# Latent attention of a decoder kernel: queries, scores and outputs from plain float32 products to three rounded products

### Which function is being tuned?

```python
q_hk = (hidden_q @ Wq.T).reshape(b, s, H, K)                 # b=4, s=256, H=16, K=128
q_big = jnp.einsum('bshk,hkq->bshq', q_hk, w_kc_q)
kv_rope = kv_c * cos[None] + _rotate_half(kv_c) * sin[None]  # 256 x 64
q_r = jnp.einsum('bshq,hqr->bhsr', q_big, W_qr)
k_r = jnp.einsum('bld,hdr->bhlr', kv_rope, W_kr)
attn = jax.nn.softmax(jnp.einsum('bhsr,bhlr->bhsl', q_r, k_r), axis=-1)
ctx_c = jnp.einsum('bhsl,bld->bhsd', attn, kv_rope)
ctx_lat = jnp.einsum('bhsd,hkd->bshk', ctx_c, w_kc_kv)
out = ctx_lat.reshape(b, s, H * K) @ Wo.T
x = _layernorm(x + out)                                      # then eight experts
```

### What was edited?

Queries, scores and outputs of the latent attention are each formed from three float32r products: low by high, high by low, high by high. For this the layer input, the context, the queries and the mixed contexts are each split in two: ScalarE copies the high (rounded) part from PSUM, and VectorE then subtracts it from the same bank for the low part. GpSimd splits `WC` in four pieces between divisions of the self-attention, and `WE` in four pieces at the start of the latent attention. The mix is done for two pairs at once, every second turn. The outputs of two pairs (a group) are added up as soon as its contexts are there, where they waited for the whole batch before; no outputs but those of the last group stand behind the loop. In the last turns of the self-attention ScalarE makes its copies ahead of the exponentials, and the context turn and the queries change their turns by one; in the latent attention the context copies stand behind the exponentials of their turn. Normalisations, expert weights and the gate's inputs move to other turns.

```diff
-QUERY_STEPS = {4: (0, 1), 5: (2, 3), 6: (4, 5), 7: (6, 7)}
+QUERY_STEPS = {5: (0, 1), 6: (2, 3), 7: (4, 5), 8: (6, 7)}
...
             def latent_queries(b, m, b_):
                 if m == 0:
+                    pe.wait_ge(wc_split, 1)
                     pe.wait_ge(xt_ready, 8 + 2 * (b // 2 + 1))
                 ps = claim(b_, (qc_done, 8 * b + m + 1))
-                for c in range(2):
-                    last = pe.matmul(ps[:, 0:S], WC[:, c, m * P:(m + 1) * P], XT[:, c, b * S:(b + 1) * S],
-                                     start=(c == 0), stop=(c == 1))
+                p, o = b // 2, b % 2 * S
+                products = [(w_, x_, c) for c in range(2) for w_, x_ in
+                            ((wc_lo, x_hi[p]), (wc_hi, x_lo[p]), (wc_hi, x_hi[p]))]
+                for i, (w_, x_, c) in enumerate(products):
+                    last = pe.matmul(ps[:, 0:S], w_[:, c, m * P:(m + 1) * P], x_[:, c, o:o + S],
+                                     start=(i == 0), stop=(i == 5))
                 last.then_inc(qc_ps, 1)
...
+                    products = ((qc_lo, kvt_hi), (qc_hi, KVT), (qc_hi, kvt_hi))
                     for s in range(2):
-                        for u in range(2):
-                            q = 64 * u
-                            last = pe.matmul(ps[u][:, s * S:(s + 1) * S], qc[b % 2][q:q + 64, i, s * P:(s + 1) * P],
-                                             KVT[q:q + 64, b * S:(b + 1) * S], start=True, stop=True)
-                            if s == 1:
-                                last.then_inc(e_s, 1)
+                        for j, (q_, k_) in enumerate(products):
+                            for u in range(2):
+                                q = 64 * u
+                                last = pe.matmul(ps[u][:, s * S:(s + 1) * S], q_[q:q + 64, i, s * P:(s + 1) * P],
+                                                 k_[q:q + 64, b * S:(b + 1) * S], start=(j == 0), stop=(j == 2))
+                                if s == 1 and j == 2:
+                                    last.then_inc(e_s, 1)
...
+                def mix(g):
+                    b, ring = g // 4, pte1 if g % 2 else pte0
+                    claim(5, (e_ctx, g + 1))
+                    pe.wait_ge(e_ev, 4 * g + 4)
+                    for m in range(2):
+                        for lt in range(2):
+                            for u in range(2):
+                                last = pe.matmul(bank[5][64 * u:64 * u + 64, m * S:(m + 1) * S], KVR[:, 2 * b + lt, 0, :],
+                                                 ring[:, 2 * m + u, lt * S:(lt + 1) * S], start=(lt == 0), stop=(lt == 1))
...
+                def out_pairs(g):
+                    b, i = g // 4, g % 4
+                    if g == 0:
+                        pe.wait_ge(we_split, 1)
+                    if i == 0:
+                        claim(6, (r_done, 4 * TILES + 2 * b + 2))
+                    pe.wait_ge(e_ctx, g + 1)
+                    products = ((ctx_lo, we_hi), (ctx_hi, we_lo), (ctx_hi, we_hi))
+                    for s in range(2):
+                        for m in range(2):
+                            for j, (c_, w_) in enumerate(products):
+                                last = pe.matmul(bank[6][:, s * D:(s + 1) * D], c_[:, g % 2, m, s * P:(s + 1) * P],
+                                                 w_[:, 2 * i + m, :], start=(i == 0 and s == 0 and m == 0 and j == 0),
+                                                 stop=(i == 3 and m == 1 and j == 2), skip_group_check=True)
...
-                    if i >= 4 and 1 <= b < B:
-                        out_piece(b - 1, i - 4)
-                    if k >= 2:
-                        mix(k - 2)
+                    if k >= 4 and k % 2 == 0:
+                        out_pairs((k - 4) // 2)
+                    if k >= 3 and k % 2:
+                        mix((k - 3) // 2)
...
+            def query_rest(n, b_):
+                dve.wait_ge(qc_round, n + 1)
+                dve.tensor_tensor(qc_lo[:, n % 8, :], bank[b_][:, 0:S], qc_hi[:, n % 8, :].bitcast(F32), ALU.subtract)\
+                   .then_inc(qc_done, 1)
...
+                def context_latents(g):
+                    dve.wait_ge(e_round, g + 1)
+                    dve.tensor_tensor(ctx_lo[:, g % 2, :, :], bank[5][:].rearrange("p (a n) -> p a n", a=2),
+                                      ctx_hi[:, g % 2, :, :].bitcast(F32), ALU.subtract).then_inc(e_ctx, 1)
...
                         move_turned(2 * (k - 2) + 1)
+                    if 1 <= k <= pairs - MH // 2:
+                        query_rest(k - 1 + MH // 2, 7)
+                    if k >= 4 and k % 2 == 0:
+                        context_latents((k - 4) // 2)
...
-            divide(0, 3 * AH, d_rec, d_norm, pd, sum_d, 6, ((0, P), (P, 3 * P)), per=2)
+            divide(0, 5 * AH // 2, d_rec, d_norm, pd, sum_d, 6, ((0, P), (P, 3 * P)), per=2)
+            pool.wait_ge(fo_cs, 4)
...
+            for q in range(4):
+                c, w = q // 2, slice(q % 2 * 512, (q % 2 + 1) * 512)
+                link(pool.tensor_copy(wc_hi[:, c, w], WC[:, c, w]))
+                last = pool.tensor_tensor(wc_lo[:, c, w], WC[:, c, w], wc_hi[:, c, w].bitcast(F32), ALU.subtract)
...
+                divide(n, n + 2, d_rec, d_norm, pd, sum_d, 6, ((0, P), (P, 3 * P)), per=2)
...
+            split_outputs(0)
+            split_outputs(1)
+            for n in range(2):
+                divide(n, n + 1, e_rec, e_norm, pe_, sum_e, 6, ((0, S), (S, 2 * S)))
+                split_outputs(n + 2)
```

More of the change, by code:

```diff
@@ L126, in build_decoder @@
         minus_half = sb("minus_half", [P, TPP])
-        WA = sb("WA", [P, 2560])
+        WA, WAr = over(("WA", 2560), ("WAr", 2560, F32R))
         wa_q, wa_kv, wa_o = carve(WA, 0, 2, D), carve(WA, 512, 2, 2 * D), carve(WA, 1536, 2, D)
@@ L139, in build_decoder @@
         w2t = carve(ternary, 4 * HP, HC, D)
-        ctx_lat_t = carve(E1, 0, 2, 8, S)
+        ctx_hi, ctx_lo = carve(ternary, 0, 2, 2, S), carve(ternary, 1024, 2, 2, S)
         abs_sum = sb("abs_sum", [P, 3])
@@ L150, in build_decoder @@
         mkckv, mo = carve(MW, 0, MH, CTX), carve(MW, 1024, MH, D)
[L151 to L155, removed]
+        WCa, WCr = over(("WCa", 2 * MH * CTX), ("WCr", 2 * MH * CTX, F32R))
+        WEa, WEr = over(("WEa", MH // 2 * D), ("WEr", MH // 2 * D, F32R))
+        WC, WE = carve(WCa, 0, 2, MH * CTX), carve(WEa, 0, MH // 2, D)
+        below = (WCa[:, :], WEa[:, :])
+        sel = carve(WEa, 0, 2 * GH, P, rows=TR)
         gate_sb = sb("gate_sb", [P, 2, NE])
@@ L159, in build_decoder @@
         KVR = sb("KVR", [P, TILES, 2, CTX])
-        KVT = sb("KVT", [P, NPAIR * PT])
-        Q0, R1 = over(("Q0", 8 * S), ("R1", 1024, F32R))
+        KVT = sb("KVT", [P, NPAIR * PT], F32R)
+        Q0, R1 = over(("Q0", 8 * S), ("R1", 8 * S, F32R))
         A0, R0, RD, RG = over(("A0", 16 * PT), ("R0", 4096, F32R), ("RD", 16 * PT, F32R), ("RG", 8 * PT, F32R))
@@ L173, in build_decoder @@
         silu_c = carve(A0, 6144, 2, PT)
-        qc, pe_, pte = [carve(Q0, 0, 8, S), carve(A0, 0, 8, S)], carve(A0, 2048, 6, 512), carve(A0, 5120, 4, 512)
+        qc_hi, qc_lo, pe_ = carve(R1, 0, 8, S), carve(RD, 0, 8, S), carve(A0, 2048, 6, 512)
+        pte0 = carve(A0, 5120, 4, 512)
         sum_e, nmax_e = carve(A0, 7168, 6, 2), carve(A0, 7180, 6, 2)
@@ L206, in build_decoder @@
         top, weight_sum = (carve(A1, 11008 + 8 * i, TILES) for i in range(2))
+        wc_hi, kvt_hi = carve(RF, 3072, 2, MH * CTX), carve(RF, 5120, NPAIR * PT)
+        wc_lo, we_hi, we_lo = carve(WCr, 0, 2, MH * CTX), carve(WAr, 0, MH // 2, D), carve(WEr, 0, MH // 2, D)
+        pte1 = carve(A1, 10240, 4, 512)
         fold_g, fold_b = carve(A0, 2048, 2, 512, rows=QCH), carve(A0, 3072, 512)
@@ L250, in build_decoder @@
             sem("fo_" + n) for n in "g gs b bs c cs e es".split())
-        kvr_done, kvt_ps, kvt_done, qc_ps, qc_done = (sem("e_" + n) for n in "kvr kvt_ps kvt qc_ps qc".split())
-        e_s, e_max, e_exp, e_rec, e_norm, e_pt, e_ev, e_av, e_ctx = (
-            sem("e_" + n) for n in "s max exp rec norm pt ev av ctx".split())
+        kvr_done, kvt_ps, kvt_round, kvt_done, qc_ps, qc_round, qc_done = (
+            sem("e_" + n) for n in "kvr kvt_ps kvt_hi kvt qc_ps qc_hi qc".split())
+        e_s, e_max, e_exp, e_rec, e_norm, e_pt, e_ev, e_av, e_round, e_ctx, e_out = (
+            sem("e_" + n) for n in "s max exp rec norm pt ev av ctx_hi ctx out".split())
+        e_x_hi, wc_split, we_split = sem("e_x_hi"), sem("e_wc"), sem("e_we")
         lg_ps, gap_done, gap_ready, gap_exp = (sem("f_" + n) for n in "lg_ps lg gap gap_exp".split())
@@ L721, in stage_d @@
                         norm_transposes(3, 0)
-                    if k == 3 * DP + 2:
+                    if k == 3 * DP + 1:
                         turn_context()
@@ L744, in latent_queries @@
                 if m == 0:
+                    pe.wait_ge(wc_split, 1)
                     pe.wait_ge(xt_ready, 8 + 2 * (b // 2 + 1))
```

(152 more changed lines are left out.)

### Where does the old version spend its time?

One profiled execution on the slowest core, in us unless ns is written; L12 is line 12 of the kernel. 1 busy time (PEld: TensorE's weight loads), 2 busy tenths in 40 slices (PEclk: granted clock), 3 DMA queues, 4 the chain that ended last, 5 costly groups with the idle time before them and its releaser, 6 DMA issues.

```text
span 723.1 us, 12749 instructions
## 1 busy us (share of the span) xinstructions
PE 631.2 (87%) x4118; PEld 484.9 (67%) x4118; DVE 474.8 (66%) x1478; ACT 394.2 (55%) x1176; POOL 265.5 (37%) x434
## 2 busy tenths in 40 slices
PE   6887878999787986888877789999999999999992
PEld 3465657878666763665655556776767888888882
DVE  2666998897968665697772276746486376554546
ACT  2513669897744337987963466745455274333220
POOL 0033966565632000554651244544354211112101
PEclk9959689999889999999977999999999999999997
DMA  8500024020021004000000000010000101000001
GB/s 244 212 1 0 2 68 152 17 87 2 1 93 53 1 1 174 2 1 1 2 1 1 1 1 1 1 44 1 1 1 1 44 19 47 24 1 1 1 0 58
DMA packets 7541, 24.77 MB, mean 34 GB/s; under 512 B 2125, under 2 KB 3085, under 8 KB 6861
## 3 DMA queue, kind: packets, MB, share of 16 engines
q1 hardware_dynamic: 7477, 23.97, 10.1%
HBM read 22.92 MB, written 1.05 MB: 33 GB/s over the span
## 4 chain that ended last, share of the span: by engine, by line
PE 64%; DVE 16%; ACT 10%; issue 7%; POOL 1%; DMA 1%; POOLq 0%; DVEq 0%; SPq 0%; ACTq 0%
PE bank L847 11%; PE bank L342 9%; PE bank L860 6%; PE bank L372 5%; PE bank L748 5%; PE bank L767 4%; PE bank L791 4%; ACT A L1076 3%; PE bank L550 2%; ACT A L961 2%; PE bank L498 2%; DVE stat L1226 2%; PE bank L393 2%; DVE A L1331 2%; PE bank L620 2%
## 5 line engine op out<-in xcount | busy, mean ns | idle before, releaser
L342 PE MATMUL bank<-ident,A 128*128 128x128 f32 x864 | 126.7, 286 | 28.0 <-POOL A L1713 12.2
L342 PEld LDWEIGHTS bank<-ident,A 128*128 128x128 f32 x864 | 101.2, 147 | 50.9 <-issue 21.4
L1713 POOL TENSOR_SCALAR A<-A 128x256 f32<-128x256 f32 x128 | 82.9, 659 | 52.1 <-DVE A L1322 50.8
L1102 ACT ACTIVATE A<-bank,A 128x256 f32<-128x256 f32 x128 | 58.9, 474 | 55.5 <-DVE A L1535 55.5
L1740 POOL TENSOR_SCALAR A<-A,sum_d 128x128 f32<-128x128 f32 (+1 forms) x128 | 57.4, 467 | 80.9 <-DVE sum_d L1498 80.8
L1740 POOL TENSOR_SCALAR A<-A 128x256 f32<-128x256 f32 x128 | 59.4, 478 | 67.6 <-DVE A L1529 67.4
L1535 DVE TENSOR_REDUCE A<-bank 128x2 f32<-128x512 f32 x64 | 43.1, 680 | 44.7 <-PE bank L767 44.7
L847 PE MATMUL bank<-RF 128*128 128x512 f32 x288 | 67.9, 391 | 0.0
L1690 POOL TENSOR_SCALAR veps<-mean_var 128x4 f32<-128x4 f32 x12 | 3.7, 310 | 170.4 <-DVE mean_var L1229 170.3
L961 ACT ACTIVATE A<-A 128x256 f32<-128x256 f32 x128 | 63.4, 500 | 0.0
L847 PEld LDWEIGHTS bank<-RF 128*128 128x128 f32 x288 | 53.3, 188 | 10.7
(11 more groups left out here) (170 smaller groups left out, 1391.6 us busy)
## 6 DMA issues: line engine op xcount, KB each, us to landing
MW<-moe_dram SPq DMA_DIRECT2D x8, 768.0 KB, 4.3
MW<-ffn_dram SPq DMA_DIRECT2D x3, 768.0 KB, 16.4
MW<-m_q_dram SPq DMA_DIRECT2D x2, 1024.0 KB, 7.9
MW<-m_o_dram SPq DMA_DIRECT2D x1, 2048.0 KB, 8.0
MW<-m_kcq_dram SPq DMA_DIRECT2D x2, 768.0 KB, 7.5
XT<-x_t_dram SPq DMA_DIRECT2D x2, 512.0 KB, 5.5
X<-x_dram SPq DMA_DIRECT2D x1, 1024.0 KB, 13.8
out_dram<-X SPq DMA_DIRECT2D x2, 512.0 KB, 2.6
```

Of the source, the lines that this page charges most:

```text
L342: return pe.transpose(dst, src, ident[:])
L1102: last = act.activation(pe_[:, n % 6, s * S:(s + 1) * S], bank[n % 3][:, s * S:(s + 1) * S], ACT.Exp, bias=nmax_e[:, n % 6, s:s + 1], accu ...
L1713: last = pool.tensor_scalar(w, w, sum_b[:, n % 4, s:s + 1], 1.0, ALU.mult, ALU.mult)
```

### How long did it take before?

| | before |
|---|---|
| median of 3 runs | 725.91 us (725.5 to 726.44) |
| the profiled execution's own time | 725.04 us |
| its span in the trace | 723.1 us |
| TensorE matmul busy | 631.2 us (87%) |
| VectorE busy | 474.8 us (66%) |
| ScalarE busy | 394.2 us (55%) |
| GpSimd busy | 265.5 us (37%) |
| chain that ended last, by engine | TensorE 64%, VectorE 16%, ScalarE 10% |

### What was expected?

The prediction took TensorE to be the limit in the latent attention. From 27 us saved there, less 13 of waits and 2 to 3 for GpSimd's splitting, about 12 us net, it forecast 714 us, range 703 to 727.

### What happened to the run time?

The edit saved 2.6% of the run time.

The changed kernel takes 706.6 us, median of 4 runs (706.28 to 706.91), beside 726.17 us for the kernel before; the ratio is 0.9738, with a 95% interval of 0.9698 to 0.9778. The span falls from 723.1 to 704.9 us.

A forecast was written before the change was run, and what follows sets the result against it.

The forecast's parts named there:

- the sum: Whole kernel: 27 us less TensorE work, less 13 of waits, less 2 to 3 for splitting, about 12 us saved.
- GpSimd's splitting: Splitting two weight matrices delays the first divisions and the end of the self-attention by perhaps 2 to 3 us.
- TensorE's saving: Latent attention: cheaper scores, queries (32 x 0.34 twice) and outputs (4 x 1.3) remove some 27 us, all on the path.
- the price of scores and queries: Latent attention, per pair of heads: 0.72 us each after the change, from 0.12 us per product, against 1.06 before.
- The loop through ScalarE and VectorE: Latent attention, maximum to next maximum via exponentials, copies, remainder: 4.5 us a turn on average; at 5.0, TensorE's saving is lost.
- 13 us of waits: Latent attention: about half of the 27 us TensorE saves comes back as waits on ScalarE and VectorE.

The follow-up runs named there:

- kernel with half of the order: Kernel before, with only the context turn one turn earlier and ScalarE's copies of context and layer input ahead of the exponentials, queries as they were: 717.26 us, ratio 0.9872.

### Why was the prediction right, and where it was not?

The prediction was 714 us, with a range of 703 to 727 and a chance of 0.88 for faster. Measured were 706.6 us. Direction and range held, but the sum behind them was wrong in its terms, and that it came out inside its range was in good part luck: the rounded products, which were to bring all of the gain, gave 2.2 us with the old order of the turns (724.95 against 727.14 us beside it), and the main cause stood nowhere in the sum.

**The main cause was put on the wrong side of the sum.** The prediction gave the end of the self-attention and the first divisions after it a loss of 2 to 3 us, for GpSimd's splitting, and the new order of the turns nothing at all. The end of the self-attention gained 12.0 us there, two thirds of the whole. The cause is the order of that stage's last turns. TensorE turned the context, transposed the layer input and made the first queries into two banks, and ScalarE emptied them only at the end of the following turn, behind four exponentials. TensorE stood 10.9 us before these banks, and the granted clock was 0.72 to 0.85, so that a block of queries that takes 1.99 us at the full clock took 3.65, and a block of outputs 3.57 where it takes 1.98: 3.2 us more. The change lets ScalarE copy first and puts the queries one turn later. That alone, in the kernel before and with every product left in plain float32, gave 711.9 us, ratio 0.9791 (0.9755 to 0.9828), 15.2 us less than the kernel before beside it. With the order undone and all rounded products kept, the kernel took 724.95 us, ratio 0.9966 (0.9944 to 0.9989). The prediction had read only the stage that the products are in, and did not price the order; the trace of the kernel before shows those waits on its chain.

That ScalarE's place in line matters so much fits the Trainium skill, "TensorE: Matmul & The Clock Gate", section "Architectural detail: the array is 16× 32×32, not 1× 128×128": it says that ScalarE and VectorE take their instructions strictly first in, first out. The trace agrees: a copy whose source was ready waited for four exponentials that stood ahead of it.

**TensorE's saving was sized too large, 27 us for 16.** The step that failed is the price of scores and queries after the change: 0.72 us each was expected, 0.91 and 0.90 were measured. The product itself was right, at 0.118 us. But a group of scores or of queries takes some 0.2 us more than its products at that step, before as after: in the scores before, eight instructions at 0.216, two by two, make 0.86 of the 1.06 us. The prediction compared a price of a short group, with this in it, with a price per product out of a group of 24, in which it hardly shows (2.87 us in all). The sum by the traces is 32 x 0.15 for scores, 24 x 0.16 for the queries made in this stage, 4 x (7.02 - 5.68) for outputs, and 16 x (2.02 - 1.88) for mixes, which the prediction had not counted: 4.8 + 3.8 + 5.4 + 2.2 = 16.2 us.

The Trainium skill, "FP8 and Floating Point Precision", section "TensorE Precision Notes", says that true FP32 takes four passes through the array. From that I estimate three products at 0.75 of one plain product. The trace has more: outputs 5.68 / 7.02 = 0.81, scores and queries 0.91 / 1.06 = 0.86, and without the 0.2 us of a group still 0.71 / 0.86 = 0.83.

**The loop through ScalarE and VectorE was read nearly right.** It was estimated at 4.5 us a turn and said to take back half of TensorE's saving. With two of three score products left out, 0.47 us less for TensorE in each turn, the kernel took 705.1 us, only about 1.6 less, and the loop (mix, context copy and remainder, maximum, exponentials, query copy and remainder) showed as 4.25 to 4.27 us a turn. But with TensorE at 4.34 in the changed kernel, and not at the 4.1 that 27 us would have given, the loop does not hold it up in the steady turns. From 432 to 496 us TensorE is busy without a gap. So the prediction counted 11 us too much of TensorE's saving and 13 us of waits that the steady turns do not have: the two errors largely cancelled.

**GpSimd's splitting was placed rightly at the first divisions and sized too small.** It was given 2 to 3 us. The first six turns of the latent attention became 6.9 us longer, with the granted clock at 0.50 from 408 to 424 us. With three of the four pieces of the output weights' split left out, the kernel took 700.6 us, some 6 less, and 4.5 of that lay in these six turns. The other 2.4 us, in which the first piece and the clock's fall ahead of it have a part, stay unexplained. What the latent attention saves is then 16.2 us of TensorE's work, of which 5.6 arrive: the first six turns are 6.9 us longer although TensorE's work in them is some 1.8 us less, 8.7 in all. The remaining 1.9 us lie in the later turns and were not traced to one cause: TensorE is idle there for 1.4 us from 496 to 512 us and for 0.6 from 528 to 536, and in the kernel before for 0.8 from 528 to 544.

**So the measured 19.6 us are** some 12 to 15 from the order at the end of the self-attention and some 3 to 5.5 from all the rest (the products, the splits and the other moved turns, of which only a part of the split was measured by itself). The order is worth 15.2 us with the plain products and 18.2 with the rounded ones, whose remainders lengthen the waits of the old order from 10.9 to 12.8 us. The prediction had 14 from the products, and a loss of 2 to 3 from the rest.

### What carries over to other kernels?

Read the waits ahead of the stage that a change is named after, wherever its diff moves a line: a copy that empties one of two banks belongs ahead of work that nobody waits for, and the stage that fills the banks can stand a turn later. When two prices are compared, take both from groups of the same length, or take the start of a group out of both. Before making the busiest engine's work cheaper still, measure how far below it the next loop lies, by leaving out a part of that work: here it was less than 0.1 us a turn.

### What did the runs show of the hardware that was not expected?

- The first weight load of a new group was not made ahead of its matmul. In the changed kernel the scores' first load starts at 442.10 us and its matmul at 442.11, while inside the group the load at 442.21 leads the matmul at 442.33. The first product of a group starts 0.21 to 0.22 us after the last of the group before it, where 0.12 is the step inside; the second pair of scores follows the first as late (442.11 and 442.33), and the ones behind it at the usual step. Together that is the 0.2 us that a group of scores pays.

```profile
441.89 0.28 PE L818 MATMUL bank<-WAr,ternary 128*128 128x256 f32 x1
442.11 0.39 PE L778 MATMUL bank<-RF,RD 64*128 64x256 f32 x2
442.33 0.28 PE L778 MATMUL bank<-KVT,R 64*128 64x256 f32 x2
```

- Float32r products on the upper and the lower half of the rows run side by side: twelve products of 64 rows take 0.91 us, as long as six of 128 rows at 0.90.
- The clock can be at half while TensorE is busy throughout: in the changed kernel it was 0.50 from 372 to 376 us with 4.00 of 4.00 us busy, after a window at 0.69 with 2.26 us busy, and 0.50 from 420 to 424 us with 4.00 busy, after four windows with 2.08 to 2.91 us busy. The kernel with half of the order had 1.00 from 372 to 376 us, after 0.57 with 3.99 us busy in the window before.
- The same low activity need not bring the clock down: the kernel with the order alone had 2.19 and 2.52 of 4 us busy from 404 to 412 us, at the start of its latent attention, and stayed at 1.00, where the changed kernel with 2.08 and 2.91 fell to 0.88 and 0.50.
